# Exponentials of a similarity attention kept in DRAM, a gate moved into a convolution stage, and expert weighting on ScalarE

### What does this kernel compute?

```python
# layer 0: a gate z beside the convolved and scanned branch
xx, z = split(einsum('oc,bchw->bohw', in_proj_w, _gn(x)))
z = silu(z)
y = selective_scan(silu(conv3x3(xx)), ...)      # four directions, 16 states
x = x + einsum('oc,bchw->bohw', out_proj_w, layernorm(y) * z)
...
# layer 2: similarity attention, softmax over both axes
xn  = x / norm(x)
sim = einsum('bnd,bmd->bnm', xn, xn) / 0.5
sim = softmax(sim, axis=-1)
sim = sim + softmax(sim, axis=-2)
y   = x - 0.1 * einsum('bnm,bmd->bnd', sim, x)
...
# layer 3: eight experts, the best two of each token, weighted
top_p, top_i = top_k(softmax(x @ router_w + router_b), 2)
top_p = top_p / sum(top_p)
expert_out = einsum('bnd,edc->bnec', x, expert_w) + expert_b
t = t + sum over k of top_p[k] * expert_out[top_i[k]]
```

### What does the change do?

The exponentials of the sums stage are written to DRAM, and the mixing stage loads them in place of making them again. In mixing, three of the seven pieces aren't merged: TensorE adds them as two products, one with the values and one with values that ScalarE has scaled. The gate of layer one is projected in the convolution stage, written to DRAM, and loaded into `u` at the end of the scan; the load of x runs beside the column norm. The margin of the padded image alone is zeroed. In the routed stage the weighting of the experts moves from one VectorE instruction to eight of ScalarE per block, and choosing and joining are moved across groups.

```diff
 def conv_stage(...)   # gate, after the two projected halves
+                for n in range(2 * NSUB, 4 * NSUB):
+                    half, i = divmod(n, NSUB)
...
+                    pe.matmul(banks[:, n % 4, 0:SUB], w["inproj"][:, half * P:(half + 1) * P], xn[:, i * SUB:(i + 1) * SUB],
+                              start=True, stop=True).then_inc(projected, 1)
...
-                for half in range(2):
-                    pool.memset(pad[:, half, :, :], 0.0).then_inc(zeroed, 1)
+                for edge in (0, PW - 1):
+                    pool.memset(pad[:, :, edge, :], 0.0).then_inc(zeroed, 1)
+                    pool.memset(pad[:, :, 1:1 + HW, edge], 0.0).then_inc(zeroed, 1)
...
+                    act.activation(z[:, half, i * SUB:(i + 1) * SUB], banks[:, n % 4, 0:SUB], ACT.Silu).then_inc(gated, 1)
...
+                    sync.dma_start(z_dram[half, :, c], z[:, half, c]).then_inc(stored, 16)
 def scan_stage(...)
+                sync.wait_ge(du_ready, 2 * NQ)
+                for half in range(2):
+                    sync.dma_start(u[:, half, :], z_dram[half]).then_inc(z_loaded, 16)
 def similarity_sums_stage(...)
-                        act.activation(junk[:, g, 0:hi - lo, :], banks[0:BT, lo:hi, 0:SUB], ACT.Exp, scale=2.0,
-                                       accum_out=parts[:, g, bass.ds(j, 1)]).then_inc(summed, 1)
+                        wait(act, stored[r][g], 16 * jj)
+                        act.activation(grown[:, r, lo * SUB:hi * SUB].rearrange("p (c x) -> p c x", x=SUB), banks[0:BT, lo:hi, 0:SUB],
+                                       ACT.Exp, scale=2.0, accum_out=parts[:, g, bass.ds(j, 1)]).then_inc(summed, 1)
...
+                        sync.dma_start(e_dram[bass.ds(j, 1), :, lo * SUB:hi * SUB].rearrange("a p x -> p (a x)"),
+                                       grown[:, r, lo * SUB:hi * SUB]).then_inc(stored[r][g], 16)
 def similarity_mix_stage(...)
+    APART = 3
+                        wait(sync, mixed, (j - EVERY) * NSUB + hi)
+                        sync.dma_start(prob[:, r, lo * SUB:hi * SUB],
+                                       e_dram[bass.ds(j, 1), :, lo * SUB:hi * SUB].rearrange("a p x -> p (a x)")).then_inc(loaded[r][g], 16)
...
+                    if c < APART:
...
+                        pe.matmul(acc[:, c, 0:SUB], val[:, r, :], prob[:, r, cut(c)], start=first, stop=False)
+                        m = pe.matmul(acc[:, c, 0:SUB], scaled[:, r, :], grown[:, r % 2, cut(c)], start=False, stop=last)
+                    else:
+                        wait(pe, m_ready, k * MERGED + c - APART + 1)
+                        m = pe.matmul(acc[:, c, 0:SUB], val[:, r, :], prob[:, r, cut(c)], start=first, stop=last)
...
-                        act.activation(prob[:, r, cut(c)], score[0:BT, 0:SUB], ACT.Exp, scale=2.0).then_inc(e_ready, 1)
...
+                    act.activation(scaled[:, r, :], val[:, r, :], ACT.Copy, scale=inv[:, r % 2:r % 2 + 1]).then_inc(scaled_ready, 1)
...
-                        if late:
+                        if late and c >= APART:
                             merge(j - 2, (r + 2) % EVERY, c)
 def routed_experts_stage(...)
-                        dve.tensor_tensor(prod[:, n % 2, :, :], ps_e[0:BT, n % 2, :, :].rearrange("p q (e c) -> p (q e) c", c=P),
-                                          gate[:, s, k, :].unsqueeze(2).broadcast_to([BT, EX3, P]), ALU.mult).then_inc(scaled, 1)
+                    for e in range(EX3):
+                        q, r = divmod(e, PER)
+                        m = act.activation(prod[:, n % 2, e, :], ps_e[0:BT, n % 2, q, r * P:(r + 1) * P], ACT.Copy,
+                                           scale=gate[:, g % 2, k, e:e + 1])
...
+                for g in range(NSUB):
+                    if g:
+                        add(g - 1)
+                    gather(g * PER)
+                    if g + 1 < NSUB:
+                        choose(g + 1)
+                    gather(g * PER + 1)
+                    gather(g * PER + 2)
+                    if g + 1 < NSUB:
+                        weights(g + 1)
+                    gather(g * PER + 3)
+                add(NSUB - 1)
 def program(...)
-                conv_stage(nc, xb, u, w)
+                conv_stage(nc, xb, u, y, z_dram, w)
...
-                    load_stage(nc, "x0b", [(xb[:, :], x[bass.ds(b, 1), :, :].rearrange("a p l -> p (a l)"))])
-                    group_norm_stage(nc, "gn0b", xb[:, :], xn[:, :], w)
-                    gate_stage(nc, xn, u, w)
                     column_norm_stage(nc, "lny", y, y, 2, w, mean=w["mean256"][:, :], eps=w["eps"][:, 0:1],
-                                      scale=w["lnw"], shift=w["lnb"])
+                                      scale=w["lnw"], shift=w["lnb"],
+                                      store=(xb[:, :], x[bass.ds(b, 1), :, :].rearrange("a p l -> p (a l)")))
```

More of the change, by code:

```diff
@@ L245, in column_norm_stage, with conv_stage @@
         sem.clear()
-def conv_stage(nc, xn, u, w):
+def conv_stage(nc, xn, u, z, z_dram, w):
     PW = HW + 2
@@ L302, in _ @@
                                  banks[:, n % 4, 0:SUB].rearrange("p (r w) -> p r w", w=HW)).then_inc(copied, 1)
+                for n in range(2 * NSUB, 4 * NSUB):
+                    half, i = divmod(n - 2 * NSUB, NSUB)
+                    act.wait_ge(projected, n + 1)
+                    act.activation(z[:, half, i * SUB:(i + 1) * SUB], banks[:, n % 4, 0:SUB], ACT.Silu).then_inc(gated, 1)
                 for c in range(ON_PE):
@@ L309, in _ @@
                                    acc[:, half, own[half], :].rearrange("p r w -> p (r w)"), ACT.Silu)
+            @block.sync
+            def _(sync):
+                for n in range(2 * NSUB):
+                    half, i = divmod(n, NSUB)
+                    c = slice(i * SUB, (i + 1) * SUB)
+                    sync.wait_ge(gated, n + 1)
+                    sync.dma_start(z_dram[half, :, c], z[:, half, c]).then_inc(stored, 16)
             @block.vector
             def _(dve):
+                dve.wait_ge(zeroed, 4)
                 for half in range(2):
@@ L325, in _ @@
                                                      op0=ALU.mult, op1=ALU.add).then_inc(taps, 1)
[L326 to L350, removed]
         sem.clear()
@@ L841, in _ @@
                         weigh(i + 3)
+                pool.wait_ge(z_loaded, 32)
             @block.sync
@@ L932, with similarity_sums_stage @@
 PART_PAIRS = ((0, 0), (0, 1), (1, 0))
-def similarity_sums_stage(nc, xn, inv_row, w):
+GROUPS = ((0, 4), (4, 7))
+def similarity_sums_stage(nc, xn, inv_row, e_dram, w):
     with ExitStack() as ctx:
@@ L949, in similarity_sums_stage, with pairs @@
         staged, scored, summed = sem("staged"), sem("scored"), sem("summed")
+        stored = [[sem(f"stored{r}{g}") for g in range(2)] for r in range(2)]
         step, spread, used = sem("step"), sem("spread"), sem("used")
-        GROUPS = ((0, 4), (4, 7))
+        def pairs(eng, body):
+            for r in range(2):
+                body(0, r, r)
+            with eng.Fori(1, NBT // 2) as jj:
+                for r in range(2):
+                    body(jj, r, jj * 2 + r)
         with nc.Block() as block:
@@ L958, in _ @@
                 run_blocks(pool, body, NBT, 2)
+                for r in range(2):
+                    for g in range(2):
+                        pool.wait_ge(stored[r][g], 16 * (NBT // 2))
             @block.tensor
@@ L1003, in similarity_sums_stage, with similarity_mix_stage @@
         sem.clear()
-def similarity_mix_stage(nc, xn, xl, xl_turned, inv_row, w):
+def similarity_mix_stage(nc, xl, xl_turned, inv_row, e_dram, w):
     EVERY = 4
+    APART = 3
+    MERGED = NSUB - APART
     with ExitStack() as ctx:
         sb, ps, sem = opened(nc, ctx, "rb")
-        key = sb("key", [P, EVERY, 2, BT], F32R)
         val = sb("val", [BT, EVERY, P])
+        scaled = sb("scaled", [BT, EVERY, P])
         prob = sb("prob", [BT, EVERY, L])
@@ L1022, in similarity_mix_stage @@
         acc = ps("acc", [P, NSUB, 512])
-        score = ps("score", [P, 512])
-        staged, scored, e_ready, p_ready = sem("staged"), sem("scored"), sem("e_ready"), sem("p_ready")
+        loaded = [[sem(f"loaded{r}{g}") for g in range(2)] for r in range(EVERY)]
+        val_ready, scaled_ready, p_ready = sem("val_ready"), sem("scaled_ready"), sem("p_ready")
         w_ready, m_ready, mixed, norm = sem("w_ready"), sem("m_ready"), sem("mixed"), sem("norm")
@@ L1028, in cut, with fours, _, body @@
             return slice(i * SUB, (i + 1) * SUB)
-        with nc.Block() as block:
[L1031 to L1038, removed]
+        def fours(eng, body):
+            for r in range(EVERY):
+                body(0, r, r)
+            with eng.Fori(1, NBT // EVERY) as jj:
+                for r in range(EVERY):
+                    body(jj, r, jj * EVERY + r)
+        with nc.Block() as block:
+            @block.sync
+            def _(sync):
+                def body(jj, r, j):
```

(167 more changed lines are left out.)

40 lines of the change are left out of this document (26 added, 14 removed).

### Where does the old version spend its time?

The page is one execution under the profiler, slowest core; times in us unless marked ns, Lnnn a source line. Parts: engine busy times, 40 slices in busy tenths (PEclk is TensorE's granted clock), DMA queues, the critical chain, the costliest instruction groups (busy, mean ns, idle before and its releaser), DMA issues. The chain is left out here.

```text
span 11856.8 us, 120798 instructions
## 1 busy us (share of the span) xinstructions
PE 9249.2 (78%) x33592; PEld 5194.7 (44%) x33592; DVE 8708.1 (73%) x9321; ACT 5113.4 (43%) x9143; POOL 6375.7 (54%) x4000
## 2 busy tenths in 40 slices
PE   6777767777677777677776998988989796777777
PEld 2333333333333333333334998656565553433434
DVE  7999969999789998799994111363727282977878
ACT  4555435555355554455551000655556461321312
POOL 6999939999489997599991001000001000532523
PEclk8999989999889999899998998988989897566676
DMA  3333313333133332233431000000000004000000
GB/s 105 96 111 110 95 65 110 99 121 97 48 124 98 111 110 69 91 110 98 122 96 41 0 0 27 0 14 0 6 9 6 9 0 136 1 13 14 0 14 6
DMA packets 249170, 705.88 MB, mean 60 GB/s; under 512 B 28518, under 2 KB 37038, under 8 KB 244407
## 3 DMA queue, kind: packets, MB, share of 16 engines
q1 hardware_dynamic: 248730, 700.99, 19.0%
HBM read 665.43 MB, written 35.45 MB: 59 GB/s over the span
## 5 line engine op out<-in xcount | busy, mean ns | idle before, releaser
L834 POOL TENSOR_TENSOR sc_g<-sc_h,sc_cs 128x784 f32<-128x784 f32 x2048 | 3753.6, 1853 | 241.7 <-DVE sc_h L790 210.9
L613 PE MATMUL sc_ps_y<-sc_g,ident 128*128 128x392 f32 x8192 | 3291.7, 540 | 111.9 <-DVE y L763 96.3
L790 DVE TENSOR_TENSOR_SCAN sc_h<-sc_a,sc_state,sc_slot 128x784 f32<-128x784 f32 x1152 | 2127.6, 1847 | 49.6 <-ACT sc_a L685 8.8
L613 PEld LDWEIGHTS sc_ps_y<-sc_g,ident 128*128 128x128 f32 x8192 | 1581.6, 207 | 1328.0 <-issue 426.7
L827 POOL TENSOR_TENSOR sc_dbu<-sc_du,sc_bs 128x784 f32<-128x784 f32 x896 | 1666.8, 1860 | 92.7 <-DVE sc_du L753 92.7
L790 DVE TENSOR_TENSOR_SCAN sc_h<-sc_slot,sc_state,sc_dbu 128x784 f32<-128x784 f32 x896 | 1641.4, 1832 | 32.9 <-POOL sc_dbu L827 27.6
L604 PE MATMUL sc_slot<-sc_stk,w_sel 96*128 96x512 bf16 (+1 forms) x2304 | 611.7, 349 | 1256.3 <-DVE sc_h L790 1256.2
L685 ACT ACTIVATE sc_slot<-sc_delta,w_A 128x784 f32<-128x784 f32 x896 | 822.0, 917 | 1222.4 <-DVE sc_h L790 1220.1
L771 DVE TENSOR_TENSOR sc_slot<-sc_du,sc_slot 128x784 f32<-128x784 f32 x1152 | 1107.0, 961 | 124.5 <-PE sc_slot L604 124.3
L685 ACT ACTIVATE sc_a<-sc_delta,w_A 128x784 f32<-128x784 f32 x1152 | 1074.3, 936 | 6.1 <-DVE sc_h L790 3.0
L604 PEld LDWEIGHTS sc_slot<-sc_stk,w_sel 96*128 96x128 bf16 x2304 | 145.6, 98 | 1956.4 <-DVE sc_h L790 1822.7
(11 more groups left out here) (313 smaller groups left out, 13655.1 us busy)
## 6 DMA issues: line engine op xcount, KB each, us to landing
sc_cs<-scan_rows SPq DMA_DIRECT2D x1024, 392.0 KB, 3.8
sc_bs<-scan_rows SPq DMA_DIRECT2D x448, 392.0 KB, 4.8
ex_up<-in_w SPq DMA_DIRECT2D x16, 1024.0 KB, 9.6
ex_down<-in_w SPq DMA_DIRECT2D x16, 1024.0 KB, 7.7
xb<-in_x SPq DMA_DIRECT2D x8, 1568.0 KB, 6.6
scan_rows<-sc_xs SPq DMA_DIRECT2D x64, 98.0 KB, 1.8
x_after_layer<-so_res SPq DMA_DIRECT2D x28, 224.0 KB, 1.9
xr<-x_after_layer SPq DMA_DIRECT2D x1, 6272.0 KB, 23.3
```

Of the source, the lines that this page charges most:

```text
L613: m = pe.matmul(ps_y[:, j, 0:HCH], w["ident"][:, :], g[:, i % GR, j * HCH:(j + 1) * HCH], start=(n == 0), stop=(n == NST - 1))
L790: dve.tensor_tensor_scan(h[:, i % HR, order], decays[:, order], inputs[:, order], state[:, k, s:s + 1], ALU.mult, ALU.add).then_inc(h_read ...
L834: pool.tensor_tensor(g[:, i % GR, :], h[:, i % HR, :], cs[:, n, :], ALU.mult).then_inc(g_ready, 1)
```

### What were the times without the change?

| what | value |
|---|---|
| median of three runs | 11,872.74 us |
| profiled execution, its own time | 11,858.38 us |
| span of its profile | 11,856.8 us |
| busy: TensorE, VectorE, ScalarE, GpSimd | 78%, 73%, 43%, 54% |
| mean granted TensorE clock of the execution | 0.865 |
| score and exponential loop of the sums stage, image one | 7,418.9 to 7,548.4 us |
| mixing stage, image one (7,570 to 7,886 us) | PE 305.59, DVE 247.41, ACT 213.08 us busy, clock 0.94, DMA 0 GB/s |
| last image's routed stage, first work of VectorE to the end of the span | 11,727.6 to 11,856.8 us |

### Did it help?

Change in run time: -4.5%.

The changed kernel takes 11,321.42 us (median of four runs, 11,311.52 to 11,351.22) against 11,866.35 us before (median of four, 11,856.97 to 11,885.27). The ratio is 0.9545, 95% interval 0.953 to 0.9561: 545 us less. The profiled execution took 11,351.22 us, the slowest of the four, with a span of 11,349.5 us; the two spans differ by 507 us.

What follows compares the result with a forecast made beforehand. It took VectorE to bound mixing, store bandwidth the sums stage, the stage after the scan layer one, and VectorE plus join waits the routed stage: 11,873 - 360 + 60 - 145 - 140 = 11,288, predicted 11,290 us, range 11,130 to 11,480.

Steps and rivals of the forecast that it cites:

- four terms: Whole kernel: mixing 360 us less, stores 60 us more, layer one 145 us less, routed stage 140 us less.
- Mixing, forecast at 360 us: Similarity mixing: VectorE sets about 7.2 us a block, 225 us an image instead of 316, 360 us less in all.
- The stores, forecast at +60 us: Sums stage: storing 1.4 MB a block takes 5.1 us instead of 4.6, 15 us more an image, 60 in all.
- a ceiling of about 276 GB/s: Sums stage: rate of one 6,272 KB transfer in 23.3 us, latency included, against about 300 GB/s asked for.
- The forecast's danger, 136 GB/s: Similarity stores and loads at only 136 GB/s: 10.3 us a block, sums stage 160 us longer an image, about 12,100 us.
- Layer one, forecast at -145 us: Second load, norm and gate stage between scan and column norm go, and taps start earlier: 145 us less over four images.
- The added 4 us: Layer one's convolution: the taps start some 4 us earlier, with the gate hidden behind them.
- The routed stage, forecast at -140 us: Routed stage: less VectorE work and no waits for the join, 35 us less an image, 140 in all.
- the waits for the join would go: Routed stage: the waits for the join disappear, part of the fall from 17.75 to about 12.7 us a group.
- the forecast's 1.22 us a block: Routed stage: VectorE work that each block loses.
- The forecast's 12.7 us a group: Routed stage: length of a group after the change, down from 17.75 us, for 35 us less an image.
- The danger of a lower clock in mixing: Similarity mixing: with TensorE less filled, a lower granted clock would take back some 200 us; called a smaller danger.

### Why the total was right and three of its four terms were not

The main cause of the 545 us is that the mixing stage of the similarity attention no longer makes its scores and first exponentials, but loads the exponentials that the sums stage stored. The similarity part alone, put into the kernel before, took 11,456 us against 11,858 us: 402 us. Some 330 to 350 us of it is the reloading, and some 50 to 70 us the three pieces of seven that TensorE adds as two products: with all seven merged on VectorE the changed kernel lost 50 us, and by mixing's own spans some 70 us. The other parts are the gate's move in layer one, 108 us from the two traces and not run alone, and the routed stage, 23 us in the profiled executions (545 - 402 - 108 leaves 35 us for it in the timed ones).

**Mixing, forecast at 360 us, came to some 400 us, and the step on what sets its pace was wrong.** The forecast said that VectorE would set about 7.2 us a block, since ten matmuls of 0.54 us make 5.4 us. The pace is 7.5 us and it is TensorE's; VectorE is busy 155.78 of 180 us, 6.5 us a block. The error was in reading the row of the product: before, it counts 1,568 where the code issues 28 blocks x 7 pieces x 4 images = 784: each FP32 product leaves two records, and their 0.54 us overlap. In 180 us TensorE did 24 blocks of ten products at a granted clock of 1.00, the higher of its two levels, 2.4 GHz: 0.75 us each, so ten need 7.5 us and not 5.4. With a fourth piece kept apart, so one product more and one merge less a block, mixing got 19 us an image longer; had VectorE set the pace, it would have got shorter. That 7.2 and 7.5 lie close is luck. The Trainium skill, "FP8 and Floating Point Precision", TensorE Precision Notes, says that true FP32 is four passes through the array; here the FP32R score products of the same 448 columns follow one another in about 0.2 us (three in 0.86 us, a single one 0.46 us long), the FP32 product in 0.75 us, between three and four times that. This fits four passes if an FP32R product is one, which no run here shows.

The base was off too. The forecast took 316 us for mixing before, a stretch that began 17 us late; it is 334 us. What held it there was read from the trace and not tested by a run: one PSUM bank held the scores, so three products, the wait for their end and ScalarE's exponential followed one another, 1.57 us a piece and 10.9 us a block, while VectorE was busy 8.8 us of a block. TensorE wasn't far from full either: three score products at 0.2 us and one product at 0.75 us make about 1.4 us of the 1.57, an estimate from the spacings above. The change took the chain and TensorE's score work away together, so no run says what more score banks alone would have brought; by that estimate some 0.2 us a piece at most. The Trainium skill, "Perfetto Trace Analysis", Identifying the Most-Contended Engine, advises against matmul busy time as a measure of distance to the roofline and offers two others, the share of peak arithmetic and weight-load time. Here TensorE set the pace of the changed stage with its weight loads at only 91 of 180 us. Its busy time of 180 us pointed the right way but is no proof: before, its records cover 305.59 of 316 us as well. The proof is that one product more a block made the stage longer.

**The stores, forecast at +60 us, cost nothing.** The forecast read a ceiling of about 276 GB/s off one transfer whose time included its latency. The sums stage's loop takes the same 133 us with 1.4 MB a block going out, at 288 GB/s. So one transfer's size over its time to landing is no ceiling for a stream of transfers. The Trainium skill, "DMA: Bandwidth & Descriptors", Bandwidth, states 341 GB/s for a single load of 1 MB; the 288 GB/s of stores here lie under it, and show only what was asked for. From the loop's end to mixing's first work it is 9.5 us, before 10.5 us, so the last stores add no wait. The forecast's danger, 136 GB/s and a time of 12,100 us, was no ceiling either, and its reading was wrong: that slice (9,782 to 10,078 us) is the one that holds the load of the experts' weights, which begins at 9,871 us, and not one outside it.

**Layer one, forecast at -145 us, gave -108 us.** The second load, norm and gate stage between the scan and the column norm went as described, and the time from VectorE's last work of the scan to its first of the norm fell from 37.1 to 8.0 us, 29 us of the 32 forecast for it. The added 4 us from an earlier start of the convolution's taps did not come: VectorE's first tap starts at 45.77 us of the span, before at 45.33 us. Zeroing the whole padded image had held up ScalarE's first copy to 39.9 us, but without it the projections come no faster to the seventh piece, for which the taps wait. The first scan ends 1.1 us later than before, so the gate beside the taps is nearly but not wholly hidden; why isn't tested. With 4 us that didn't come and 3 and 1 us lost, 36 us forecast an image became 27 to 28.

**The routed stage, forecast at -140 us, gave 23 us, and the failed step is that the waits for the join would go.** They grew: VectorE waits 124.9 us for the join in all, 43.5 us before. VectorE did lose the forecast's 1.22 us a block, 108 us of work became 73.6 in the last image's stage, but the stage lost only 10 us: what was saved became waiting. (The forecast's 12.7 us a group also isn't its own two terms: 17.75 less four times 1.22 and less the 1.55 us of the join is 11.3.) VectorE's addition stood at the head of each group, ahead of the next choice of experts, and ScalarE's third and fourth weightings stood behind the exponential of that choice. So join, add, gather, choose, exponential, weighting and the next expert products formed one loop through three engines, 14.9 to 18.2 us a group instead of 12.7. With the addition moved behind the choice and the second gathering the kernel took 72 us less and a group 13.8 us. TensorE is then busy 94.76 of 105 us; whether it is the next limit, no run tests.

**The danger of a lower clock in mixing did not come:** its granted clock was 1.00 over 24 blocks, and its premise failed with the pace: TensorE was not less filled but had work in all of the 180 us. So the total of 11,290 us against 11,321 us measured was close by luck, because terms cancelled: mixing and the stores came out about 100 us better than forecast, and layer one and the routed stage about 150 us worse.

### What carries over to other kernels?

Divide a row's count by the number of instructions that the code issues before you multiply its mean: with two overlapping records per FP32 product, the distance between starts is the cost, not the mean. When an engine's work goes to another one, write down the order of instructions on every engine and follow one turn of the loop; an instruction at the head of an in-order queue that waits for another engine holds up all that stands behind it. A wait on a load whose buffer is freed by a third engine is that engine's pace, and adding one instruction there shows whose it is.

### What did the runs show of the hardware that was not expected?

A store of 1.4 MB a block ran at 288 GB/s beside TensorE, busy 126 of 133 us, and ScalarE without lengthening either's work. TensorE's granted clock behind mixing differed between executions. In image one, in the second norm after it, the changed kernel's profile shows 0.50, the lower level of 1.2 GHz, from 7,706 to 7,725 us. The kernel before falls to that level in the same place, 0.55 on the mean from 7,914 to 7,920 us, but shows 1.00 from 7,920 to 7,934 us. In both TensorE had no work for 6.4 us before that norm. From mixing's last work to the choice of experts the kernel before took 52 to 58 us an image, the changed kernel 55 to 67 us, and the kernel with the similarity stages alone 54 to 56 us. With the addition moved in the routed stage, far behind it, one image took 63 us and three 54. So it varies from image to image of one kernel, behind the same code. It makes 31 us over four images of the changed kernel's profile, which is the slowest of its four executions by 28 us; that the clock accounts for all of it isn't shown.
